# Four layers of low-rank adapters on eight cores: a reordering of gate/up and down, with two weight pieces multiplied exactly

## What was changed

On TensorE the gate/up low-rank product moves behind piece 4's exact products, with four more warm matmuls ahead of piece 2; chunk 1's adapter product moves between the high and the low weights of piece 6; pieces 9 and 10 (chunk 2) are multiplied exactly; `act_transpose(2)` and chunks 0 and 1 of down's low-rank product move ahead of pair 13, and pair 14 goes behind the last of down's low-rank product. On ScalarE and VectorE the splitting of chunk 0's adapter rows moves ahead of `t_gu`, chunk 1's stays behind it, chunk 2's goes behind piece 8; the splitting of pieces 9 and 10 is gone; `silu(2)` and `product(2)` move ahead of piece 12; ScalarE's high parts of pieces 14 and 15 and of layer 1's rows change places with their neighbours. The split buffer loses the columns of pieces 9 and 10.

```diff
--- before.py
+++ after.py
@@ -46,12 +46,12 @@
 GATE0_AT, UP0_AT = 0, 1024
 
 
-EXACT = C0 + [5]
+EXACT = C0 + [5, 9, 10]
 OVER = {11: 2, 12: 3, 13: 4, 14: 5, 15: 6, 16: 7, 17: 8, 18: 9, 19: 10}
 RAW_AT = [RAW_GU[n] if n not in OVER else RAW_GU[OVER[n]] for n in range(PIECES)]
 
 
-SPLIT = [n for n in C1 if n not in EXACT] + C2 + DOWN + W2 + W3
+SPLIT = [n for n in C1 if n not in EXACT] + [n for n in C2 if n not in EXACT] + DOWN + W2 + W3
 SPLIT_AT = {n: sum(PIECE_COLS[m] for m in SPLIT[:i]) for i, n in enumerate(SPLIT) if n not in W2 + W3}
 SPLIT_COLS = SPLIT_AT[15] + 1024
 SPLIT_AT |= {n: 1024 * i for i, n in enumerate(W2 + W3)}
@@ -381,37 +381,36 @@
             copy(x_hl[:, 0, :], x_raw(0, KT)).then_inc(x_hi, 1)
             act.wait_ge(bias_landed, 16)
             copy(l3_b_rows[ROWS:L3_ROWS, :], l3_b_raw[ROWS:L3_ROWS, :]).then_inc(bias_hi, 1)
+            gu_b_hi(0)
             act.wait_ge(low_done, LOW_N["gu"])
             act.wait_ge(index_landed, 16)
             for w in range(2):
                 nc.scalar.activation(t_gu[w][:, :], low("gu", slice(0, ROWS)), ACT.Copy,
                                      scale=gu_scale[w]).then_inc(t_hi, 1)
-            for c in range(CHUNKS):
-                gu_b_hi(c)
+            gu_b_hi(1)
             unit_hi(6, None)
             silu(0)
             unit_hi(7, None)
             unit_hi(8, None)
+            gu_b_hi(2)
             act_hi_part(0, CHUNK_TILES[0])
-            unit_hi(9, None)
             silu(1)
-            unit_hi(10, None)
             act_hi_part(1, CHUNK_TILES[1])
             unit_hi(11, None)
+            silu(2)
             unit_hi(12, None)
-            silu(2)
             a_hi("down_a", down_a_cols, down_a_raw[:, 0:(FT - 1) * RANK], RANK)
             unit_hi(13, None)
-            unit_hi(14, None)
             act.wait_ge(act_transposed, CHUNKS)
             copy(act_tail[0:TAIL, :], banks[0:TAIL, ACT_T, tile(2)]).then_inc(act_tail_ready, 1)
             act_hi_part(2, CHUNK_TILES[2][:2])
-            b_hi_rows(gathered["l1_b"], l1_b_rows[0:BLOCK, :], l1_b_raw[:, :])
-            unit_hi(15, 0)
-            unit_hi(15, 1)
+            unit_hi(14, None)
             act.wait_ge(low_done, LOW_N["down"])
             nc.scalar.activation(act_tail[TAIL:P, :], low("down", slice(0, BLOCK)), ACT.Copy,
                                  scale=L0_SCALE).then_inc(down_t_ready, 1)
+            unit_hi(15, 0)
+            unit_hi(15, 1)
+            b_hi_rows(gathered["l1_b"], l1_b_rows[0:BLOCK, :], l1_b_raw[:, :])
             a_hi("l2_a", l2_a_cols, l2_a_raw[:, :], RANK2)
             unit_hi(16, 0)
             unit_hi(16, 1)
@@ -514,29 +513,28 @@
                l3_b_rows[ROWS:ROWS + 1, :]).then_inc(bias_ready, 1)
             a_copies("gu_a", gu_a_cols, gu_a_raw[:, :])
             mid = slice(BLOCK, 2 * BLOCK)
+            gu_b_rest(0)
             dve.wait_ge(t_hi, T_HI_N["up"])
             for w in range(2):
                 nc.vector.scalar_tensor_tensor(
                     out=t_gu[w][mid, :], in0=low("gu", mid), in1=t_gu[w][mid, :].bitcast(F32),
                     scalar=gu_scale[w][mid, :], op0=ALU.mult, op1=ALU.subtract).then_inc(t_ready, 1)
-            for c in range(CHUNKS):
-                gu_b_rest(c)
+            gu_b_rest(1)
             unit_lo(6, None)
             product(0)
             unit_lo(7, None)
             unit_lo(8, None)
             act_lo_part(0, CHUNK_TILES[0])
-            unit_lo(9, None)
+            gu_b_rest(2)
             product(1)
-            unit_lo(10, None)
             act_lo_part(1, CHUNK_TILES[1])
             unit_lo(11, None)
+            product(2)
             unit_lo(12, None)
-            product(2)
             a_lo("down", down_a_cols, down_a_raw[:, 0:(FT - 1) * RANK], RANK)
             unit_lo(13, None)
+            act_lo_part(2, CHUNK_TILES[2][:2])
             unit_lo(14, None)
-            act_lo_part(2, CHUNK_TILES[2][:2])
             a_copies("l1_a", l1_a_cols, l1_a_raw[:, :])
             unit_lo(15, 0)
             unit_lo(15, 1)
@@ -590,6 +588,12 @@
                     last = mm(gate_bank(0), x_raw(0), w_raw[:, GATE0_AT:GATE0_AT + HID], start=True)
                 elif n == 1:
                     last = mm(up_bank(0), x_raw(0), w_raw[:, UP0_AT:UP0_AT + HID], start=True)
+                elif n in C2:
+                    w = raw_piece(n)
+                    for i in range(2):
+                        k, at = 2 * C2.index(n) + i, 2 * i * CHUNK_W[2]
+                        for dst, col in ((gate_bank(2), at), (up_bank(2), at + CHUNK_W[2])):
+                            last = mm(dst, x_raw(k), w[:, col:col + CHUNK_W[2]], start=(k == 0))
                 else:
                     c, k, w = (0, n - 1, raw_piece(n)) if n in C0 else (1, n - C1[0], raw_piece(n))
                     mm(gate_bank(c), x_raw(k), w[:, 0:HID], start=(k == 0))
@@ -682,38 +686,37 @@
             for k in range(KT):
                 nc.tensor.matmul(banks[:, RESID[k // 2], tile(k % 2)], x_raw(k), identity[:, :], is_transpose=True,
                                  start=(k % 2 == 0), stop=True, skip_group_check=True)
+            keep_warm(4)
             gu_exact(2)
             gu_exact(3)
+            gu_exact(4)
             pe.wait_ge(cols_copied, COPIED_N["gu"])
             for k in range(KT):
                 last = mm(low("gu", slice(0, ROWS)), three_blocks(gu_a_cols, k), x_raw(k), start=(k == 0))
             last.then_inc(low_done, 1)
-            gu_exact(4)
             gu_exact(5)
             gate_up_lora(0)
-            gate_up_lora(1, last=False)
             pe.wait_ge(x_lo, X_N["x"])
             gu_split(6, 0)
+            gate_up_lora(1, last=False)
             gu_split(6, 1)
             gu_split(7, 0)
             act_transpose(0)
             gu_split(7, 1)
             gu_split(8, 0)
             gu_split(8, 1).then_inc(gate_up_done, 1)
-            gu_split(9, 0)
-            gu_split(9, 1)
+            gu_exact(9)
             act_transpose(1)
-            gu_split(10, 0)
-            gu_split(10, 1)
+            gu_exact(10)
             gate_up_lora(2)
             down_pair(11)
             down_pair(12)
-            down_pair(13)
             act_transpose(2)
             down_low(0)
             down_low(1)
+            down_pair(13)
+            down_low(2)
             down_pair(14)
-            down_low(2)
             pe.wait_ge(tail_landed, 16)
             pe.wait_ge(gathered["down_b"], 16)
             pe.wait_ge(down_t_ready, 1)
```

## What the kernel has to compute

```python
def lora_add(base, inp, A, B):                      # layer 0, ids per batch row
    t = jnp.einsum('bri,bni->bnr', Ab, inp)
    return base + jnp.einsum('bor,bnr->bno', Bb, t) * SCALE
gate = lora_add(x @ W_gate.T, x, A_gate, B_gate)    # 512 -> 1376
up   = lora_add(x @ W_up.T,   x, A_up,   B_up)
down = lora_add((silu(gate) * up) @ W_down.T, act, A_down, B_down)
x = x + down
x = x + (x @ B1.T) @ A1.T                           # layer 1, rank 16
x = x + x @ W2.T + 0.5 * (x @ A2) @ B2.T            # layer 2, rank 32
x = x + x @ W3.T + bias + (x @ A3.T) @ B3.T         # layer 3, rank 16
```

## Baseline

| what | value |
|---|---|
| median of 3 runs | 59.12 us (59.12 to 59.36) |
| profiled execution | 58.81 us, span 56.9 us on the slowest core (55.4 to 56.9 over the cores) |
| PE busy | 49.0 us (86%), 299 matmul instructions |
| DVE busy | 32.9 us (58%) |
| ACT busy | 29.8 us (52%) |
| DMA | 11.91 MB, mean 209 GB/s |

### Profiler output for the unedited kernel

The page is one execution under the profiler, slowest core; times in us unless marked ns, Lnnn a source line. Parts: engine busy times, 40 slices in busy tenths (PEclk is TensorE's granted clock), DMA queues, the critical chain, the costliest instruction groups (busy, mean ns, idle before and its releaser), DMA issues.

```text
span 56.9 us, 817 instructions; the slowest of 8 cores (55.4 to 56.9 us)
## 1 busy us (share of the span) xinstructions
PE 49.0 (86%) x299; PEld 38.8 (68%) x299; DVE 32.9 (58%) x55; ACT 29.8 (52%) x56; POOL 20.2 (35%) x22
## 2 busy tenths in 40 slices
PE   1985998792999969999999999988999999899920
PEld 1963854130844637857999999957887999699700
DVE  3002043102069999969989997599626735787310
ACT  1800044000199493599199862939668839941320
POOL 4000860000000078669898820491593570000000
PEclk9999999999999999999999999999999999999999
DMA  0299889999999998999999999994000000000022
GB/s 0 43 332 201 279 317 297 314 303 252 335 403 350 343 344 279 336 341 324 335 314 295 292 303 323 375 340 190 14 0 12 0 0 6 0 0 0 0 86 98
DMA packets 3799, 11.91 MB, mean 209 GB/s; under 512 B 674, under 2 KB 946, under 8 KB 3796
## 3 DMA queue, kind: packets, MB, share of 16 engines
q1 hardware_dynamic: 3332, 11.15, 61.5%
q0 software_dynamic: 320, 0.71, 4.3%
q10 hardware_dynamic: 144, 0.01, 0.2%
HBM read 11.60 MB, written 0.26 MB: 209 GB/s over the span
## 4 chain that ended last, share of the span: by engine, by line
PE 45%; DMA 22%; DVE 14%; ACT 9%; issue 4%; ACTq 0%
PE banks L573 40%; DMA gu_a_raw<-gu_a,index 14%; DMA index_parts_sb<-index_parts 8%; DVE w_hl L456 6%; ACT w_hl L339 4%; DVE gu_b_rows L456 3%; PE banks L672 3%; PE banks L630 2%; DVE gu_b_rows L475 2%; ACT act_hl L339 1%; ACT out_nat L339 1%; DVE gu_a_cols L465 1%; ACT x_nat L339 1%; ACT t_gate L387 1%; DVE t_gate L519 1%
## 5 line engine op out<-in xcount | busy, mean ns | idle before, releaser
L456 DVE TENSOR_TENSOR w_hl<-w_raw,w_hl 128x512 fp32r<-128x512 f32 (+2 forms) x19 | 19.2, 1039 | 2.9 <-ACT w_hl L339 2.8
L573 PE MATMUL banks<-w_hl,x_hl 128*128 128x256 f32 (+2 forms) x90 | 16.9, 325 | 0.7 <-DVE w_hl L456 0.5
L339 ACT ACTIVATE w_hl<-w_raw 128x512 fp32r<-128x512 f32 (+2 forms) x19 | 15.8, 856 | 0.2 <-DMA w_raw<-down_pairs 0.2
L573 PEld LDWEIGHTS banks<-w_hl,x_hl 128*128 128x128 f32 x90 | 13.3, 189 | 2.4 <-DVE w_hl L456 1.3
L573 PE MATMUL banks<-w_raw 128*128 128x512 f32 x20 | 9.8, 613 | 1.3 <-DMA w_raw<-piece 0.8
L573 PE MATMUL banks<-w_hl,act_hl 128*128 128x256 f32 x60 | 7.9, 286 | 0.0
L573 PE MATMUL banks<-warm 128*128 128x256 f32 x32 | 6.8, 357 | 1.2 <-DVE warm L501 1.2
L573 PEld LDWEIGHTS banks<-w_hl,act_hl 128*128 128x128 f32 x60 | 7.5, 190 | 0.1
L573 PEld LDWEIGHTS banks<-w_raw 128*128 128x128 f32 x20 | 3.4, 189 | 5.2 <-issue 2.4
L573 PEld LDWEIGHTS banks<-warm 128*128 128x128 f32 x32 | 5.4, 242 | 1.7 <-DVE warm L501 1.2
L300 POOL DMA_INDIRECT down_a_raw<-down_a,index x1 | 1.7, 1749 | 12.2 <-DMA w_raw<-gu 12.2
(11 more groups left out here) (70 smaller groups left out, 56.0 us busy)
## 6 DMA issues: line engine op xcount, KB each, us to landing
w_raw<-gu SPq DMA_DIRECT2D x7, 512.0 KB, 12.2
w_raw<-down_pairs SPq DMA_DIRECT2D x5, 512.0 KB, 13.8
w_raw<-l_w SPq DMA_DIRECT2D x4, 512.0 KB, 13.3
w_raw<-gu SPq DMA_DIRECT2D x2, 704.0 KB, 16.1
w_raw<-piece SPq DMA_DIRECT2D x1, 448.0 KB, 5.9
w_raw<-piece SPq DMA_DIRECT2D x1, 320.0 KB, 4.1
out<-out_nat SPq DMA_DIRECT2D x2, 128.0 KB, 1.7
w_raw<-down_tail SPq DMA_DIRECT2D x1, 192.0 KB, 14.2
```

The costliest lines, as they stand in the source:

```text
L339: return nc.scalar.activation(dst, src, ACT.Copy)
L456: return nc.vector.tensor_tensor(dst, src, hi.bitcast(F32), ALU.subtract)
L573: return nc.tensor.matmul(dst, stationary, moving, start=start, stop=True, skip_group_check=True)
```

## On the chip

The kernel now needs 3.6% more time.

The changed kernel is slower: 61.59 us (61.45 to 63.61, 4 runs) against 59.24 us (59.12 to 59.99, 4 runs) for the kernel before. The ratio is 1.036, 95% interval 1.025 to 1.047. The forecast was 58.3 us. Most kernels here, old or new, have some executions that take longer than their others, in part at a lower clock on one die: the times given are medians of all executions, while ratios and intervals leave the slow ones out, so a ratio is not the quotient of two of these times.

The account below looks back on a forecast made before the run. The prediction took TensorE as the bound from the gu_a product to the end of the down projection. Its terms, -1.2 + 0.2 + 0.1 = -0.9 us, took 59.12 to 58.2 us, taken as 58.3, range 57.5 to 59.3.

Parts of the forecast that it names:

- With piece 4's products put there, the wait is filled: Gate/up front on TensorE: products of piece 4, 1.8 us, fill the 1.03 us idle wait for the gu_a columns.
- Chunk 1's adapter product later, and chunk 2's rows split later, so that the short wait for piece 6's low part goes: Gate/up front: VectorE readies piece 6's low part some 1.3 us earlier; TensorE reaches piece 9 about 1.2 us earlier.
- Exact pieces 9 and 10 cost 0.2 us net: Gate/up chunk 2 on TensorE: exact products add 0.9 us, about 0.65 us of waiting goes; net loss 0.2 us.
- `silu(2)` ahead of piece 12 costs a few tenths, and the tail's wait of 0.45 us is filled: Down projection: TensorE loses a few tenths at pieces 12 and 13; pair 14 fills 0.45 us before the exact tail; these cancel.
- The layers behind keep their chain: Behind the down projection: later layers stay unchanged, so 59.12 - 0.9 = 58.2 us, taken as 58.3.

## Afterwards

### Why the prediction was wrong

The change made the kernel 3.6% slower (59.24 to 61.59 us; interval 2.5% to 4.7%), where 58.3 us was forecast. The main cause is two moves in the order of work. The gate/up low-rank product went behind piece 4 on TensorE, where before it had filled the time until piece 4 landed: put back alone, it brought the ratio to the kernel before from 1.036 to 1.023. Layer 1's high rows went behind piece 15 on ScalarE, so that GpSimd now works on them beside the VectorE instructions that layer 1 waits for: put back alone, ahead of ScalarE's wait for down's low-rank product, they brought it to 1.019. With both put back it was 1.005 (1.000 to 1.010), 59.18 us, against 60.66 us with the product alone put back and 60.04 us with the rows alone.

- **"With piece 4's products put there, the wait is filled": this step failed, and it is the first half of the loss.** The forecast took the wait of 1.03 us for the gathered columns from the slowest core and took piece 4 as landed at 13.2 us. The other seven cores waited 0 to 0.76 us for the columns. With piece 4 ahead of the low-rank product, five cores waited 0.46 to 1.82 us for piece 4, and the 1.0 us of the low-rank product came on top. The first adapter product starts at 18.71 us (median), not 16.93, and TensorE comes to chunk 0's transposes 1.2 us later, where the forecast had it 1.2 us earlier by piece 9. Not all of the 1.8 us is the order's: two cores without a wait for piece 4 were late because ten warm matmuls near the start took 3.12 us on them. Over all traces, the product starts at 18.2 us in the three kernels with the low-rank product behind piece 4 (median of 24 cores) and at 17.2 us in the five with it ahead (40 cores), so about 1 us is the order's. The time agrees: with layer 1's rows put back in both, the kernel took 60.04 us with the product behind piece 4 and 59.18 with it ahead.
- **Chunk 1's adapter product later, and chunk 2's rows split later, so that the short wait for piece 6's low part goes: right.** From the first adapter product to chunk 0's transposes took 4.47 us before and 3.92 after, 0.55 us won.
- **Exact pieces 9 and 10 cost 0.2 us net: near.** Eight instructions of one piece take 2.37 us (25.51 to 27.88), 0.30 us each, so 4.7 us for both pieces where 4.9 was forecast. From chunk 0's transposes to the first down pair takes 7.80 us instead of 7.67. With this part alone on the kernel before, it took 59.35 us, 0.7% longer (0.2 to 1.3%), of which the stage of these pieces shows 0.1 us. That an exact product costs more than three split ones agrees with the Trainium skill, page "FP8 and Floating Point Precision", section "TensorE Precision Notes", which says that true FP32 takes four passes through the array: a 352-column exact product takes 0.59 us here, a split one 0.17.
- **`silu(2)` ahead of piece 12 costs a few tenths, and the tail's wait of 0.45 us is filled: half right.** The wait went, but the stage from the first down pair to the exact tail took 8.45 us against 8.24; the two did not cancel. On the chain of waits `silu(2)`, piece 12's high part and its low part follow one another. No run tried this move alone, and the order of down's products changed in the same stage, so which of them costs the 0.2 us is not shown.
- **"The layers behind keep their chain": this step failed, and it is the second half.** The forecast priced ScalarE's moves for TensorE alone and never asked what GpSimd and VectorE would do. Layer 1's rows went behind piece 15 on ScalarE, so GpSimd took them up at 40.05 us, beside VectorE's subtractions of piece 16, which took 2.36 us for two instead of 1.29. The wait for down's low-rank product, now ahead of piece 15's high parts, made VectorE start piece 15 at 38.98 us. Together they held back VectorE's copy of x and, with layer 2's rows on GpSimd beside piece 17, `t_l1`. The stage from the first x transpose to layer 1's transposed product took 4.61 us instead of 3.10 (medians of the cores). With layer 1's rows put back alone it took 3.63 us. With piece 15's high parts alone put back ahead of the wait it took 3.75 us, ratio 1.020.

The sum in the one execution traced of each kernel: 1.8 us in front, 0.4 won up to the down pairs, 0.3 lost up to the transposes, 1.5 lost behind them, 3.2 us on medians over the cores. The slowest core's time grew by 2.35 us, as the cores of the kernel before were spread more unevenly in their executions: its slowest one started its first adapter product 1.3 us behind the median, that after only 0.6.

With the low-rank product, layer 1's rows and piece 15's high parts all put back, the kernel took 59.8 us (1.009, interval 1.004 to 1.014), slower than was expected of it: on four cores layer 2's rows on GpSimd then came early enough to meet piece 16, and the stage behind the first x transpose took 4.0 to 4.1 us; on three others, the slowest among them, piece 15 landed late and held up the exact tail, whose input ScalarE now copied only behind piece 15. The four warm matmuls were not tried alone; with the low-rank product ahead of piece 4 the first adapter product starts at 17.2 us with them (24 cores of three kernels) and at 17.0 us without (16 cores of two), which is no more than such medians differ by between kernels with the same front, so no cost of theirs shows. The order of down's products was not tried alone either.

### What to carry to other kernels

An idle time ahead of an instruction on the slowest core is that core's: look at all cores, and look at what lands next, before filling it with something that has its own transfer to wait for. When the order of one engine is changed, follow its outputs through every engine that takes them, the unhurried one (GpSimd) too: its work may be off the path and still land beside an instruction that is on it. A speed-up upstream can move such a collision rather than remove it, and it can put an instruction that waits for a transfer ahead of one that TensorE needs.

### What the runs showed of the hardware

- VectorE's subtraction of two operands in SBUF and GpSimd's row work hold each other up. In the timelines of all eight kernels, on all cores, 133 single 128x512 subtractions of VectorE with no GpSimd instruction beside them took 0.68 or 0.69 us each. Of 26 that were overlapped by GpSimd for 50 to 90% of their time, the median took 1.23 us. 74 overlapped for less than half took 0.69 to 1.07 us, and 23 overlapped for over 90% took 0.69 us. In the last group it is GpSimd's side that is long: its subtraction of 32x512 takes 1.27 us alone and up to 1.82 us beside VectorE. A VectorE copy with one operand was held up too: layer 1's columns (128x384) took 0.35 us alone and 0.77 us on all 24 cores where the copy began during a GpSimd cast and ended 0.2 us behind it (the three kernels with layer 1's rows put back early). The Trainium skill, page "SBUF — State Buffer", section "SBUF: two separate sides", says that the shared port pair is an exclusive lock, held for a whole instruction by whichever starts first, and that it concerns, beside VectorE's 2-port performance mode, VectorE instructions with two SBUF inputs against GpSimd ones that read SBUF. The times agree with such a lock. What VectorE loses looks like the rest of GpSimd's instruction, 0.4 to 0.55 us here, and not a share of its own: 0.28 became 0.69 us for 128x128, and 0.69 became 1.23 us for 128x512.
- The ten warm matmuls between pieces 0 and 1 took 1.74 to 3.12 us, depending on the core and the execution, in kernels old and new alike (1.75 to 2.46 us on the cores of the kernel before). On core 3 after, where they took 3.12 us, exact piece 1 starts at 9.28 us against 7.13 on core 7 before, while the granted clock is shown as 1.00 there. What makes them long was not settled.
